# A narrower wait ahead of the key projection, later row statistics, and a rearranged head in a cross-attention and FFN kernel

## The chip, the cores and the metric

One core of a Trainium2 chip. The metric is the device time of one execution in microseconds; the kernel before has a median of 263.31 us over 3 runs (263.28, 263.31, 264.36). Smaller is better. Engines are called TensorE (PE in the profile, with PEld for its weight loads), VectorE (DVE), ScalarE (ACT), GpSimd (POOL) and SyncE (SP).

## The reference, cut to what matters

Four sequences of 256 rows of 128 values attend to contexts of 512 rows of 96 values, with 16 heads of 64; then one feed-forward layer with 512 hidden values (the router's weight is set to 1 for expert 0, so only that expert counts).

```
xn  = layernorm(x)
q, k, v = xn @ Wq, ctx @ Wk, ctx @ Wv          # 16 heads of 64
attn = softmax(q k^T / 8)                      # per head, 256 x 512
x   = x + (attn v) @ Wo + bo
t   = layernorm(x)
y   = t + relu(t @ w1[0] + b1[0]) @ w2[0] + b2[0]
out = x + layernorm(y) * gamma + beta
```

## The kernel before, in words

Work is cut into 32 units: unit u is batch u // 8 and head pair u % 8. A unit needs scores of 256 queries against 512 keys for two heads, that is four tiles of 128x512, one in each `score_bank`. The other four PSUM banks are `ptr_lo` and `ptr_hi` (transposed probabilities of the lower and upper 64 queries of a tile, and many other things in turn), `proj_bank` (keys) and `pv_bank` (products with the values, and pieces of the values).

Each engine has its own instruction list, written out by hand, with semaphores between them. The order in which a unit u passes through the engines:

- TensorE (`block.tensor`, loop over u): `transpose_probs(u, 0)`, `scores(u + 1)`, `transpose_probs(u, 1)`, `times_values(u - 1)`, `project_q(u + 2)` into `ptr_lo`, then a wait for `hi_kept >= 2u + 2`, then the unit's extra work that writes `ptr_hi` (transposes of x, output projection, hidden layer, second layer, each in certain units), `project_k(u + 3)` into `proj_bank`, and a piece of the values into `pv_bank`. Projections and scores are done as three products of high and low halves (`three`, lines 682 to 686).
- VectorE: the copy of `ptr_hi` to `probsT` (`keep_transposed`, line 557, raises `hi_kept`), the row maxima of `scores(u + 1)` (`row_max`, line 542), the low halves of keys and queries (`keep_k_lo`, `keep_q_lo`), the reciprocals of the row sums (`row_rden`, line 547), and the residuals and normalisations of the rows of the batch before (`residual`, `norm2`, `finish_y`).
- ScalarE: exponentials (`exp_tile`, line 399, with the row sums), the copy of `ptr_lo` to `probsT` (line 405, raises `lo_kept`), the high halves of keys and queries, the copies of values (`keep_values`, line 395, raises `v_kept`).
- GpSimd: the normalisation of the probabilities, four of 128x512 a unit (`norm`, line 256), the splitting of weights and contexts in high and low halves, and small row work. It can't start one before the `row_rden` of the same tile.

`hi_kept` counts VectorE's copies, two a unit: the first of unit u brings it to 2u + 1, the second to 2u + 2. TensorE may write `ptr_hi` again once the second is done. In units 11, 19 and 27 (`TT_SLOT`) the rows of the batch before are normalised by `norm2` on VectorE and transposed by `transpose_t` into `ptr_hi`. In unit 29 the second layer of batch 2 is computed into `proj_bank` and `finish_y` adds it and takes its statistics.

Ahead of the loops stands a head: it loads, normalises the first rows, makes the first keys, queries and value pieces, and casts the weights as they arrive (`high_half` on ScalarE, `low_half` on GpSimd).

Of the kernel before, what the change touches and what calls it, by code (L numbers as in the profile page):

```python
# [13 lines left out]
def xattn_ffn_kernel(nc, x, ctxT, Wq, Wk, Wv, Wo, bo, w1, b1T, w2, b2, gamma, beta, out):  # L14
# [18 lines left out]
    with ExitStack() as ctx:  # L33
# [78 lines left out]
        wv_rest_hi, wk_rest_hi, wq_rest_hi = sem("wv_rest_hi"), sem("wk_rest_hi"), sem("wq_rest_hi")  # L112
# [110 lines left out]
        def _(pool):  # L223
# [84 lines left out]
            low_half(ctx_lo[:, 0:NK], ctx_sb[:, 0:NK], ctx_hi[:, 0:NK], ctx_hi_made, ctx_lo_made)  # L308
            low_half(wv_lo[:, lower], wv_sb[:, lower], wv_hi[:, lower], wv_hi_made, wv_lo_made)
            low_half(wk_lo[:, lower], wk_sb[:, lower], wk_hi[:, lower], wk_hi_made, wk_lo_made)  # L310
            low_half(wq_lo[:, lower], wq_sb[:, lower], wq_hi[:, lower], wq_hi_made, wq_lo_made)

# [4 lines left out]
            for u in range(UNITS):  # L317
                b, p = divmod(u, PAIRS)
                fb = b - 1

                if u == 1:
                    low_half(wv_lo[:, upper], wv_sb[:, upper], wv_hi[:, upper], wv_rest_hi, wv_rest)
                if u == 2:
                    low_half(wq_lo[:, upper], wq_sb[:, upper], wq_hi[:, upper], wq_rest_hi, wq_rest)
                if u == 3:
                    split_ctx(1)
                if u == 4:
                    normalise_x(1)
                if u == 5:
                    split_ctx(2)  # L330
                if u == 6:
                    normalise_x(2)
                if u == 7:
                    x_and_bias()
                if u == 13:
                    normalise_x(3)
                if u == 14:
                    split_ctx(3)
                if fb >= 0 and p == 2:
                    rstd2(fb, 0)  # L340
                if fb >= 0 and p == 3:
                    rstd2(fb, 1)
                if fb >= 0 and p == 4:
                    biases_of_rows(fb, 0)
                    biases_of_rows(fb, 1)
                if fb >= 0 and p == 7:
                    rstd3(fb)
                if u + 1 < UNITS:
                    norm(u + 1, 0)
                    norm(u + 1, 1)  # L350
                if u + 1 < UNITS:
                    norm(u + 1, 2)
                    norm(u + 1, 3)
                if fb >= 0 and p == 7:
                    finish_rows(fb)
                if b >= 2 and p == 0:
                    store_rows(b - 2)
# [10 lines left out]
        def _(act):  # L368
# [69 lines left out]
            keep_values(0, 0, 0, ptr_hi)  # L438
            exp_tile(0, 2)
            keep_values(1, 0, 1, proj_bank)  # L440
            exp_tile(0, 3)

            for u in range(UNITS):
# [9 lines left out]
                if u == 0:  # L453
                    high_half(wv_hi[:, upper], wv_sb[:, upper], ld_wv[1], wv_rest_hi)
                    high_half(wq_hi[:, upper], wq_sb[:, upper], ld_wq[1], wq_rest_hi)
                if 0 < u and u + 2 < UNITS:
                    keep_k_hi(u + 2)
                if more:
                    exp_tile(u + 1, 0)
                if u == 0:  # L460
                    keep_k_hi(2)
# [7 lines left out]
                if more and not rows_slot:  # L469
# [5 lines left out]
                if u + 2 < UNITS:  # L475
                    keep_q_hi(u + 2)
                if u in XT_SLOTS:
                    keep_xT_hi(XT_SLOTS[u])
                if u == 0:
                    keep_values(3, 0, 3, ptr_hi)  # L480
# [24 lines left out]
        def _(dve):  # L505
# [70 lines left out]
            def finish_y(fb):  # L576
                dve.wait_ge(tb2_made, fb * TT + TT)
                dve.wait_ge(y_done, fb + 1)
                if fb > 0:
                    dve.wait_ge(y_centred, fb)  # L580
                nc.vector.tensor_tensor(y_sb[:, :, :], y_bank(fb)[:, 0:NQ].rearrange("p (t d) -> p t d", t=TT),
                                        tb2[:, :, :], ALU.add).then_inc(y_made, 1)
                dve.wait_ge(y_made, fb + 1)
# [12 lines left out]
            keep_k_lo(1, ptr_lo)  # L596
            row_max(0, 0)
# [4 lines left out]
            keep_q_lo(1, pv_bank)  # L602
# [3 lines left out]
            for u in range(UNITS):  # L606
# [9 lines left out]
                if u == 0:  # L616
                    keep_transposed(0, 1)
# [3 lines left out]
                if 0 < u and u + 2 < UNITS:  # L621
                    keep_k_lo(u + 2)
                if more:
                    row_rden(u + 1, 0)
                if u == 0:
                    keep_k_lo(2)
                if more:
                    row_max(u + 1, 2)
                    row_rden(u + 1, 1)
                if u > 0:  # L630
                    keep_transposed(u, 1, ptr_hi if more else score_bank[3])
# [3 lines left out]
                if u + 2 < UNITS:  # L635
# [11 lines left out]
                if has_second_layer(u):  # L647
                    finish_y(fb)
# [32 lines left out]
        def _(pe):  # L681
# [127 lines left out]
            pe.wait_ge(ctx_lo_made, 1)  # L809
            pe.wait_ge(wv_lo_made, 1)  # L810
            value_piece(0, 0, 0, ptr_hi)
            value_piece(0, 0, 1, proj_bank)

            for u in range(UNITS - 1):
                b, p = divmod(u, PAIRS)
                fb = b - 1
                if u == 0:

                    pe.wait_ge(k_lo_made, 2)
                    pe.wait_ge(v_kept, 1)  # L820
                else:
# [4 lines left out]
                    if u < 3:  # L826
                        pe.wait_ge(v_kept, 3 + u)
# [22 lines left out]
                else:  # L850

                    pe.wait_ge(wk_lo_made, 1)
                    pe.wait_ge(v_kept, 2)
                    project_k(2)
                    pe.wait_ge(q_lo_made, 2)
                    value_piece(0, 0, 2, pv_bank)
                if u + 2 < UNITS:
# [3 lines left out]
                    if u + 2 == 4:  # L861
                        pe.wait_ge(wq_rest, 1)
# [4 lines left out]
                pe.wait_ge(hi_kept, 2 * u + 2)  # L867
                if u == 0:
                    value_piece(0, 0, 3, ptr_hi)
# [19 lines left out]
                if u + 3 < UNITS:  # L889
# [6 lines left out]
                    project_k(u + 3)  # L896
                if fb >= 0 and p == TT_SLOT:
                    transpose_t(fb, ptr_hi)
# [99 lines left out]
```

## Time and profile before

| | before |
|---|---|
| median of runs | 263.31 us |
| profiled execution | 264.34 us |
| its span, first to last instruction | 262.5 us |
| mean granted TensorE clock | 0.990 |
| TensorE busy | 250.0 us (95%) |
| ScalarE busy | 195.9 us (75%) |
| VectorE busy | 188.0 us (72%) |
| GpSimd busy | 176.7 us (67%) |

The profile is one execution. Start and duration are in microseconds from the start of the span. A matmul's duration is modelled and overlaps the next one's, so the step from start to start says more than the duration. The bracket behind a row is the idle time of that engine ahead of it and who ended it; "issue" means that nothing in the profile did.

### The profile page before, as it was taken

The numbers are of one execution on the slowest core, as the hardware profiler recorded it, in microseconds if no ns is written. First come the engines' busy times: TensorE is split into PE (matmuls) and PEld (weight loads), VectorE is DVE, ScalarE is ACT, GpSimd is POOL, SyncE is SP. The second block draws the span as 40 slices with busy tenths as digits, with TensorE's granted clock in tenths as the row PEclk, the third lists the DMA queues.
The fourth block names the chain that finished last, engine by engine and source line by source line (L and its number), as shares of the span: only waits on it lengthen the run. The fifth ranks groups of instructions, "written<-read, shape, count | busy, mean of one in ns | idle before, by whom it ended". The sixth has DMA issues, their size and how long they took to land.

```text
span 262.5 us, 6451 instructions
## 1 busy us (share of the span) xinstructions
PE 250.0 (95%) x2474; PEld 184.4 (70%) x2474; DVE 188.0 (72%) x471; ACT 195.9 (75%) x483; POOL 176.7 (67%) x215
## 2 busy tenths in 40 slices
PE   7878999999999999999999999999999999998973
PEld 3456777777777767777777777777777786775863
DVE  1687778787787777667788767668877667677234
ACT  3788888888886868886887767896888657976320
POOL 1847888989767548787678448666588456864742
PEclk9999999999999999999999999999999999999987
DMA  6950000000000000000000000000000000000000
GB/s 173 262 168 0 2 2 0 2 2 1 2 0 2 1 4 0 2 0 2 2 0 22 0 4 1 2 0 2 2 0 24 0 2 1 2 0 4 18 5 20
DMA packets 5582, 4.87 MB, mean 19 GB/s; under 512 B 496, under 2 KB 4592, under 8 KB 5552
## 3 DMA queue, kind: packets, MB, share of 16 engines
q1 hardware_dynamic: 5440, 4.26, 6.2%
q8 instruction: 20, 0.33, 0.5%
q10 hardware_dynamic: 112, 0.20, 0.4%
q14 instruction: 10, 0.08, 0.1%
HBM read 3.93 MB, written 0.52 MB: 17 GB/s over the span
## 4 chain that ended last, share of the span: by engine, by line
PE 83%; DVE 9%; ACT 3%; DMA 2%; issue 1%; POOL 1%; POOLq 0%; DVEq 0%
PE pv_bank L760 19%; PE score_bank L730 16%; PE ptr_lo L747 11%; PE ptr_hi L766 5%; PE proj_bank L684 4%; PE ptr_lo L684 3%; DVE negmax L542 3%; PE proj_bank L686 3%; PE proj_bank L685 3%; PE pv_bank L684 2%; PE pv_bank L686 2%; PE pv_bank L685 2%; PE ptr_hi L781 2%; DMA x_sb<-in_x 2%; PE ptr_hi L789 2%
## 5 line engine op out<-in xcount | busy, mean ns | idle before, releaser
L256 POOL TENSOR_TENSOR probs<-probs,rden 128x512 f32<-128x512 f32 x125 | 127.7, 1040 | 62.4 <-DVE rden L547 58.5
L399 ACT ACTIVATE probs<-score_bank,negmax 128x512 f32<-128x512 f32 x128 | 87.9, 687 | 15.8 <-DVE negmax L542 14.1
L542 DVE TENSOR_REDUCE negmax<-score_bank 128x1 f32<-128x512 f32 x128 | 84.4, 681 | 1.0 <-PE score_bank L730 0.3
L557 DVE COPY probsT<-ptr_hi 128x512 f32<-128x512 f32 x63 | 42.9, 682 | 27.8 <-PE ptr_hi L747 27.3
L760 PE MATMUL pv_bank<-probsT,values 128*64 128x256 f32 x496 | 60.4, 385 | 0.0
L747 PEld LDWEIGHTS ptr_lo<-ident,probs 64*128 64x128 f32 x504 | 38.1, 138 | 18.0 <-issue 13.0
L747 PE MATMUL ptr_lo<-ident,probs 64*128 64x64 f32 x504 | 42.8, 225 | 2.2 <-DVE probs L552 1.0
L760 PEld LDWEIGHTS pv_bank<-probsT,values 128*64 128x64 f32 x496 | 32.8, 136 | 15.7
L747 PE MATMUL ptr_hi<-ident,probs 64*128 64x64 f32 x504 | 42.9, 225 | 0.0
L405 ACT ACTIVATE probsT<-ptr_lo 128x512 f32<-128x512 f32 x63 | 37.4, 593 | 3.3 <-PE ptr_lo L747 2.4
L747 PEld LDWEIGHTS ptr_hi<-ident,probs 64*128 64x128 f32 x504 | 38.1, 138 | 0.0
L547 DVE RECIPROCAL rden<-den 128x1 f32<-128x1 f32 x128 | 20.3, 158 | 21.7 <-ACT probs L399 17.9
L395 ACT ACTIVATE values<-pv_bank 128x512 f32<-128x512 f32 x28 | 16.8, 599 | 22.5 <-PE pv_bank L686 22.4
L730 PE MATMUL score_bank<-k_hi,q_hi 64*128 64x512 f32 x128 | 28.2, 434 | 0.6 <-ACT probs L399 0.3
L730 PE MATMUL score_bank<-k_hi,q_lo 64*128 64x512 f32 x128 | 25.5, 392 | 0.0
L399 ACT ACTIVATION_READ_ACCUMULATOR probs<-score_bank,negmax 128x1 f32 x128 | 25.4, 199 | 0.0
L730 PE MATMUL score_bank<-k_lo,q_hi 64*128 64x512 f32 x128 | 25.3, 388 | 0.0
L523 DVE TENSOR_TENSOR k_lo<-proj_bank,k_hi 128x512 fp32r<-128x512 f32 x31 | 21.1, 682 | 1.0 <-ACT k_hi L391 1.0
L391 ACT ACTIVATE k_hi<-proj_bank 128x512 fp32r<-128x512 f32 x31 | 18.5, 595 | 1.1 <-PE proj_bank L706 0.6
L684 PE MATMUL proj_bank<-ctx_hi,wk_hi 96*128 96x512 f32 x30 | 15.0, 500 | 0.6 <-DVE probsT L557 0.6
L730 PEld LDWEIGHTS score_bank<-k_hi,q_hi 64*128 64x128 f32 x128 | 12.5, 188 | 2.7 <-ACT probs L399 0.7
L684 PEld LDWEIGHTS ptr_lo<-xnT_hi,wq_hi 128*128 128x128 f32 x30 | 5.6, 186 | 12.1 <-issue 11.2
(157 smaller groups left out, 382.2 us busy)
## 6 DMA issues: line engine op xcount, KB each, us to landing
ctx_sb<-in_ctxT SPq DMA_DIRECT2D x1, 576.0 KB, 8.5
wq_sb<-in_Wq SPq DMA_DIRECT2D x2, 256.0 KB, 5.4
wo_sb<-in_Wo SPq DMA_DIRECT2D x1, 512.0 KB, 9.5
w_sb<-in_w SPq DMA_DIRECT2D x2, 256.0 KB, 7.5
wk_sb<-in_Wk SPq DMA_DIRECT2D x2, 192.0 KB, 5.4
wv_sb<-in_Wv SPq DMA_DIRECT2D x2, 192.0 KB, 5.6
x_sb<-in_x SPq DMA_DIRECT2D x1, 384.0 KB, 6.9
out<-out_sb SPq DMA_DIRECT2D x3, 128.0 KB, 2.3
```

The source lines that it names most:

```text
L256: nc.gpsimd.tensor_tensor(probs[:, u % 2, i, :], probs[:, u % 2, i, :], rden[:, u % 2, i:i + 1].to_broadcast([P, NK]), ALU.mult).then_inc( ...
L391: nc.scalar.activation(k_hi[:, u % 3, :], src[:, :], ACT.Copy).then_inc(k_hi_made, 1)
L399: nc.scalar.activation(probs[:, u % 2, i, :], score_bank[i][:, :], ACT.Exp, bias=negmax[:, u % 2, i:i + 1], accum_out=den[:, u % 2, i:i + ...
L405: nc.scalar.activation(probsT[:, u % 2, :, :, cols(2 * qt, DH)], src[:, :].rearrange("k (h t q) -> k h t q", h=2, t=KT), ACT.Copy).then_in ...
L523: nc.vector.tensor_tensor(lo, full, hi.bitcast(F32), ALU.subtract).then_inc(s_made, 1)
L542: nc.vector.tensor_reduce(negmax[:, u % 2, i:i + 1], score_bank[i][:, :], AX_X, ALU.max, negate=True).then_inc(maxed, 1)
L547: nc.vector.reciprocal(rden[:, u % 2, i:i + 1], den[:, u % 2, i:i + 1]).then_inc(rden_made, 1)
L557: nc.vector.tensor_copy(probsT[:, u % 2, :, :, cols(2 * qt + 1, DH)], src[:, :].rearrange("k (h t q) -> k h t q", h=2, t=KT)).then_inc(hi_ ...
L684: nc.tensor.matmul(dst, w_hi, m_hi, start=True, stop=False)
L730: ins = nc.tensor.matmul(score_bank[2 * qt + h][:, :], qq[r, s, q], kk[r, s3, :], start=(term == 0), stop=(term == 2))
L747: ins = nc.tensor.transpose(dst[:, cols(h * KT + kt, DH)], probs[r, u % 2, 2 * qt + h, cols(kt, P)], ident[r, r])
L760: ins = nc.tensor.matmul(pv_bank[cols(h, DH), 0:NQ], values[:, kt, c:c + DH], probsT[:, u % 2, h, kt, :], start=(kt == 0), stop=(kt == KT ...
```

## The change

- TensorE waits for `hi_kept >= 2u + 2` only in units where something is written to `ptr_hi` right behind it; in the units of `TT_SLOT` the wait goes behind `project_k`, ahead of `transpose_t`.
- VectorE's copy of the second transposes goes ahead of the reciprocal of the second tile (in unit 0 too, where it stood right behind the first two maxima).
- `finish_y` is split in `keep_y` and `stats_of_y`. For batch 2 they move from the end of unit 29 to unit 30: `keep_y` behind the first two maxima, `stats_of_y` to the end.
- Head: `project_k(2)` goes right behind `scores(0)`; value pieces 0 to 3 go to `ptr_lo`, `pv_bank`, `pv_bank`, `pv_bank` instead of `ptr_hi`, `proj_bank`, `pv_bank`, `ptr_hi`; `keep_q_lo(1)` goes ahead of the first maxima; the order on ScalarE in unit 0 follows.
- The casts of the upper halves of `Wv` and `Wq` go from ScalarE to GpSimd: the first in the head, the second in front of the subtraction in unit 2.

```diff
 # GpSimd
             low_half(ctx_lo[:, 0:NK], ...)
+            low_half(wk_lo[:, lower], ...)
             low_half(wv_lo[:, lower], ...)
-            low_half(wk_lo[:, lower], ...)
             low_half(wq_lo[:, lower], ...)
+            pool.wait_ge(ld_wv[1], 16)
+            nc.gpsimd.tensor_copy(wv_hi[:, upper], wv_sb[:, upper]).then_inc(wv_rest_hi, 1)
...
                 if u == 2:
-                    low_half(wq_lo[:, upper], wq_sb[:, upper], wq_hi[:, upper], wq_rest_hi, wq_rest)
+                    pool.wait_ge(ld_wq[1], 16)
+                    split(wq_hi[:, upper], wq_lo[:, upper], wq_sb[:, upper], wq_rest, 0)
 # ScalarE
             exp_tile(0, 1)
-            keep_values(0, 0, 0, ptr_hi)
             exp_tile(0, 2)
-            keep_values(1, 0, 1, proj_bank)
+            keep_values(0, 0, 0, ptr_lo)
+            keep_values(1, 0, 1)
             exp_tile(0, 3)
...
                 keep_transposed(u, 0)
-                if u == 0:
-                    high_half(wv_hi[:, upper], wv_sb[:, upper], ld_wv[1], wv_rest_hi)
-                    high_half(wq_hi[:, upper], wq_sb[:, upper], ld_wq[1], wq_rest_hi)
-                if 0 < u and u + 2 < UNITS:
+                if u + 2 < UNITS:
                     keep_k_hi(u + 2)
                 if more:
                     exp_tile(u + 1, 0)
-                if u == 0:
-                    keep_k_hi(2)
...
-                if more and not rows_slot:
+                if more and u > 0 and not rows_slot:
                     exp_tile(u + 1, 2)
...
                     keep_q_hi(u + 2)
+                if u == 0:
+                    exp_tile(1, 2)
                 if u in XT_SLOTS:
                     keep_xT_hi(XT_SLOTS[u])
                 if u == 0:
-                    keep_values(3, 0, 3, ptr_hi)
+                    keep_values(3, 0, 3)
 # VectorE
-            def finish_y(fb):
+            def keep_y(fb):
...
+            def stats_of_y(fb):
                 dve.wait_ge(y_made, fb + 1)
...
             keep_k_lo(1, ptr_lo)
+            keep_q_lo(1, pv_bank)
             row_max(0, 0)
             row_max(0, 1)
             row_max(0, 2)
             first_norm(0)
             first_norm(1)
-            keep_q_lo(1, pv_bank)
...
                     row_max(u + 1, 1)
-                if u == 0:
-                    keep_transposed(0, 1)
+
+                if u + 2 == UNITS:
+                    keep_y(LAST - 1)
                 if fb >= 0 and p == TT_SLOT:
                     norm2(fb, 0)
                     norm2(fb, 1)
-                if 0 < u and u + 2 < UNITS:
+                if u == 0:
+                    row_rden(1, 0)
+                if u + 2 < UNITS:
                     keep_k_lo(u + 2)
-                if more:
+                if more and u > 0:
                     row_rden(u + 1, 0)
-                if u == 0:
-                    keep_k_lo(2)
                 if more:
                     row_max(u + 1, 2)
+                keep_transposed(u, 1, ptr_hi if more else score_bank[3])
+                if more:
                     row_rden(u + 1, 1)
-                if u > 0:
-                    keep_transposed(u, 1, ptr_hi if more else score_bank[3])
+                if u == 0:
+                    keep_q_lo(2)
                 if more:
                     row_max(u + 1, 3)
                     row_rden(u + 1, 2)
-                if u + 2 < UNITS:
+                if 0 < u and u + 2 < UNITS:
                     keep_q_lo(u + 2)
...
-                if has_second_layer(u):
-                    finish_y(fb)
+                if has_second_layer(u) and fb < LAST - 1:
+                    keep_y(fb)
+                    stats_of_y(fb)
+                if u + 2 == UNITS:
+                    stats_of_y(LAST - 1)
 # TensorE
             pe.wait_ge(ctx_lo_made, 1)
+            pe.wait_ge(wk_lo_made, 1)
+            project_k(2)
             pe.wait_ge(wv_lo_made, 1)
-            value_piece(0, 0, 0, ptr_hi)
-            value_piece(0, 0, 1, proj_bank)
+            pe.wait_ge(k_lo_made, 2)
+            value_piece(0, 0, 0, ptr_lo)
+            pe.wait_ge(q_lo_made, 2)
+            value_piece(0, 0, 1, pv_bank)
...
-                    if u < 3:
-                        pe.wait_ge(v_kept, 3 + u)
+                    if u == 2:
+                        pe.wait_ge(v_kept, 5)
...
-                    pe.wait_ge(wk_lo_made, 1)
                     pe.wait_ge(v_kept, 2)
-                    project_k(2)
-                    pe.wait_ge(q_lo_made, 2)
                     value_piece(0, 0, 2, pv_bank)
...
-                        pe.wait_ge(wq_rest, 1)
+                        pe.wait_ge(wq_rest, 2)
...
                     project_q(u + 2, ptr_lo)
-                pe.wait_ge(hi_kept, 2 * u + 2)
-                if u == 0:
-                    value_piece(0, 0, 3, ptr_hi)
+                if u == 1 or u in XT_SLOTS or fb >= 0 and (p in OUT_SLOTS or hidden_of(u) or has_second_layer(u)):
+                    pe.wait_ge(hi_kept, 2 * u + 2)
...
                     project_k(u + 3)
+                if u == 0:
+                    pe.wait_ge(v_kept, 3)
+                    value_piece(0, 0, 3, pv_bank)
                 if fb >= 0 and p == TT_SLOT:
+                    pe.wait_ge(hi_kept, 2 * u + 2)
                     transpose_t(fb, ptr_hi)
```

## Rows read from the trace of the kernel before

**Rows 1.** Table by stage: window, length, PE, PEld, DVE, ACT, POOL, granted clock, DMA.

```profile
30.00:63.00 33.00, 33.00 (x348) 23.76 (x347) 27.37 (x69) 29.08 (x73) 29.08 (x33) 1.00 0.01 2
```

**Rows 2.** Timeline of TensorE, unit 2 into unit 3: start, duration, engine, line, instruction.

```profile
34.95 0.28 PE L686 MATMUL ptr_lo<-xnT_hi,wq_lo 128*128 128x256 f32 x1
35.15 0.50 PE L684 MATMUL proj_bank<-ctx_hi,wk_hi 96*128 96x512 f32 x1
35.48 0.39 PE L685 MATMUL proj_bank<-ctx_lo,wk_hi 96*128 96x512 f32 x1
...
36.74 0.27 PE L747 MATMUL ptr_lo<-ident,probs 64*128 64x64 f32 x1
...
38.73 0.21 PE L747 MATMUL ptr_lo<-ident,probs 64*128 64x64 f32 x1
```

**Rows 3.** Timeline of TensorE, unit 0, behind the projection of queries.

```profile
20.47 0.28 PE L686 MATMUL ptr_lo<-xnT_hi,wq_lo 128*128 128x256 f32 x1
20.59 0.40 PE L684 MATMUL ptr_hi<-wv_hi,ctx_hi 96*128 96x512 f32 x1
20.83 0.40 PE L685 MATMUL ptr_hi<-wv_lo,ctx_hi 96*128 96x512 f32 x1
```

**Rows 4.** Timeline of VectorE, unit 2.

```profile
33.52 0.67 DVE L542 TENSOR_REDUCE negmax<-score_bank 128x1 f32<-128x512 f32 x1
34.34 0.16 DVE L547 RECIPROCAL rden<-den 128x1 f32<-128x1 f32 x1
34.42 0.67 DVE L557 COPY probsT<-ptr_hi 128x512 f32<-128x512 f32 x1
```

**Rows 5.** Timeline of TensorE, unit 11.

```profile
98.06 0.28 PE L686 MATMUL ptr_lo<-xnT_hi,wq_lo 128*128 128x256 f32 x1
98.54 0.51 PE L684 MATMUL proj_bank<-ctx_hi,wk_hi 96*128 96x512 f32 x1 [0.20 <-DVE probsT L557]
```

**Rows 6.** Timeline of TensorE, unit 9.

```profile
81.33 0.28 PE L686 MATMUL ptr_lo<-xnT_hi,wq_lo 128*128 128x256 f32 x1
81.53 0.49 PE L766 MATMUL ptr_hi<-wo_sb,attnT 128*128 128x128 f32 x2
```

**Rows 7.** Timeline of GpSimd, units 2 to 7.

```profile
33.68 4.19 POOL L256 TENSOR_TENSOR probs<-probs,rden 128x512 f32<-128x512 f32 x4 [0.97 <-DVE rden L547]
37.82 0.61 POOL L231 CAST ctx_hi<-ctx_sb 96x512 fp32r<-96x512 f32 x1
...
66.73 4.19 POOL L256 TENSOR_TENSOR probs<-probs,rden 128x512 f32<-128x512 f32 x4
```

**Rows 8.** Timeline of all engines, head to the first transposes of unit 1.

```profile
11.40 1.30 POOL L237 TENSOR_TENSOR wq_lo<-wq_sb,wq_hi 128x512 fp32r<-128x512 f32 x1
...
13.44 0.49 DVE L552 TENSOR_SCALAR probs<-probs,rden 128x512 f32<-128x512 f32 x1
...
14.43 0.42 DVE L532 SCALAR_TENSOR_TENSOR q_lo<-pv_bank,q_hi 128x256 fp32r<-128x256 f32 x1
...
19.00 0.60 ACT L391 ACTIVATE k_hi<-proj_bank 128x512 fp32r<-128x512 f32 x1 [0.44 <-PE proj_bank L686]
...
20.14 0.39 PE L684 MATMUL ptr_lo<-xnT_hi,wq_hi 128*128 128x256 f32 x1 [0.49 <-ACT probsT L405]
...
22.92 0.24 PE L747 MATMUL ptr_lo<-ident,probs 64*128 64x64 f32 x1 [0.78 <-ACT values L395]
```

**Rows 9.** The chain that ended last, unit 30: start, length, what.

```profile
237.41 0.57 DVE probsT L557
...
240.75 0.60 DVE probsT L557
...
241.39 1.38 PE proj_bank L766 x10
```

**Rows 10.** Timeline of TensorE, unit 30.

```profile
237.28 0.40 PE L730 MATMUL score_bank<-k_hi,q_lo 64*128 64x512 f32 x2
238.08 0.25 PE L747 MATMUL ptr_lo<-ident,probs 64*128 64x64 f32 x1 [0.41 <-issue]
```

More of the change, by code:

```diff
@@ L111, in xattn_ffn_kernel @@
         wv_hi_made, wv_lo_made = sem("wv_hi_made"), sem("wv_lo_made")
-        wv_rest_hi, wk_rest_hi, wq_rest_hi = sem("wv_rest_hi"), sem("wk_rest_hi"), sem("wq_rest_hi")
+        wv_rest_hi, wk_rest_hi = sem("wv_rest_hi"), sem("wk_rest_hi")
         wv_rest, wk_rest, wq_rest = sem("wv_rest"), sem("wk_rest"), sem("wq_rest")
@@ L308, in _ @@
             low_half(ctx_lo[:, 0:NK], ctx_sb[:, 0:NK], ctx_hi[:, 0:NK], ctx_hi_made, ctx_lo_made)
+            low_half(wk_lo[:, lower], wk_sb[:, lower], wk_hi[:, lower], wk_hi_made, wk_lo_made)
             low_half(wv_lo[:, lower], wv_sb[:, lower], wv_hi[:, lower], wv_hi_made, wv_lo_made)
-            low_half(wk_lo[:, lower], wk_sb[:, lower], wk_hi[:, lower], wk_hi_made, wk_lo_made)
             low_half(wq_lo[:, lower], wq_sb[:, lower], wq_hi[:, lower], wq_hi_made, wq_lo_made)
+            pool.wait_ge(ld_wv[1], 16)
+            nc.gpsimd.tensor_copy(wv_hi[:, upper], wv_sb[:, upper]).then_inc(wv_rest_hi, 1)
             norm(0, 2)
@@ L817, in _ @@
                 if u == 0:
-                    pe.wait_ge(k_lo_made, 2)
                     pe.wait_ge(v_kept, 1)
```

## The prediction

> **What bounds the kernel now.** I read the page first, which has TensorE busy 95% of the span, and then the table by stage, which is sharper: from 30 to 63 us TensorE is busy in all 33.00 us, at a granted clock of 1.00 (the 2.4 GHz level), while VectorE has 27.37, ScalarE 29.08 and GpSimd 29.08 [rows 1]. So in the units (a unit is one of the 32 pairs of heads) only what shortens TensorE's own row of instructions counts. Busy is not the same as full speed, so I next read TensorE's timeline of one ordinary unit, start by start. Start-to-start steps show pauses that "busy" hides.
>
> In unit 2 the last matmul of `project_q` starts at 34.95, the first of `project_k` at 35.15 and its second at 35.48 [rows 2]: 0.53 us for two steps. In unit 0 the same place, a projection onto 256 columns and then three matmuls over 512, runs 20.47, 20.59, 20.83 [rows 3]: 0.36 us. There the wait before the second group had long been met. So the wait `hi_kept >= 2u + 2` costs 0.53 - 0.36 = 0.17 us in unit 2: 0.08 of plain waiting and 0.10 because the first weights come only after it. What it waits for is on VectorE: the copy of `probsT` from `ptr_hi` at 34.42, 0.67 long, over at 35.09 [rows 4], 0.06 ahead of TensorE's start. I compared these starts in all units 2 to 29: the step after the last matmul of `project_q` is 0.16 to 0.21 us in 25 of them and 0.47 to 0.48 in units 11, 19 and 27, where two row normalisations stand ahead of that copy; one of each kind is in [rows 2, 5].
>
> Two stages are not bound by TensorE: the head (up to 23 us), where it waits for copies, and the end of unit 30, where the chain goes through VectorE; I read them last, below.
>
> **The wait and the earlier copy, units 1 to 29.** Two edits act together. (a) `hi_kept` is no longer waited for ahead of `project_k` in units 2, 3, 4, 6, 7, 15, 23, 24 (nothing writes `ptr_hi` there), and in 11, 19, 27 it moves behind `project_k`. (b) On VectorE the copy goes ahead of `row_rden(u+1, 1)`. The maximum before it starts at 33.52 and ends at 34.19; the reciprocal, which waits for ScalarE's exponential, is at 34.34, the copy at 34.42 [rows 4]. So the copy can begin at 34.19 and end at 34.86, 0.23 earlier. TensorE wants its next weights at 34.95, so 17 units that keep the wait (5, 8, 9, 10, 12, 13, 14, 16, 17, 18, 20, 21, 22, 25, 26, 28, 29) should find it met too, by some 0.03 to 0.09 us.
>
> - Eight units without the wait: two-step totals 0.53 to 0.55, less 0.36, 0.18 each, 1.4 us.
> - Units 11, 19, 27: 98.06 to 98.54 is 0.48 [rows 5] against 0.12, and the exposed weight load adds 0.10 as in unit 2: 0.46 each, 1.4 us. `transpose_t` then waits, but `project_k` covers it: it ends 0.7 us after the old stall began, and the copy (over at 98.48 now) is done by then. Without that cover the 0.3 us would return.
> - The 17 kept units: 81.33 to 81.53 [rows 6] against 0.12 saves at least 0.08 each (1.4 us). The exposed weight load can't be read there, since the following matmuls are merged; if it is as in unit 2, it is 0.18 (3.0 us). I take 0.14, 2.4 us, nearer to unit 2's row, which is the same wait.
> - Unit 1 keeps the wait and has 0.13 over the 0.36: 0.1 us.
>
> What is late next? The reciprocal now runs behind the copy, about 0.4 us later than at 34.34, and GpSimd's second normalisation waits for it. GpSimd starts its four at 33.68 and takes 4.19, some 1.05 each [rows 7], so the second would start at 34.9 or 35.0 instead of 34.7 and end at 36.0, against TensorE's transposes at 36.74 [rows 2], which come 0.18 earlier: 0.5 us left. The fourth ends near 38.1 instead of 37.87, needed at 38.73 less 0.18: 0.4 us left. Over units 4 to 8 GpSimd has almost no idle time (the four at 66.73 begin without any) [rows 7]; carrying its load against a shorter unit, I find about 0.2 us left at the tightest, in unit 8. So I charge nothing, but the cover is thin.
>
> **The two casts.** ScalarE loses two, GpSimd gets both; its cast of 96x512 takes 0.61 [rows 7]. The one in unit 2 adds about 0.7 ahead of the four at 33.68, which had 0.97 idle before them [rows 7]: hidden, with 0.3 to spare; uncovered it would cost 0.4. The one in the head follows `wq_lo`, 11.40 to 12.70 [rows 8], and ends near 13.3, where GpSimd idles until the first `norm`.
>
> The Trainium skill, "SBUF — State Buffer", section "Who interferes with whom", speaks against this move: VectorE and GpSimd share one port pair, and a VectorE `tensor_scalar` in its two-port mode and a GpSimd instruction shut each other out for a whole instruction. The place would be VectorE's normalisation at 13.44 [rows 8]. No row before shows a cast beside it. From the rows, cast over at 13.3 and normalisation at 13.44, they miss each other by 0.1 us and the sum has nothing for it; had they met, at most one cast, 0.6 us, would stand in the head.
>
> **The head.** `project_k(2)` moves behind the first scores, where TensorE idles anyway, so ScalarE no longer waits 0.44 for it at 19.00 [rows 8]; the first two value pieces go to `ptr_lo` and `pv_bank`; `keep_q_lo(1)` moves from 14.43 [rows 8] to before the first maxima, which frees 0.4 us ahead of the last maximum. Against it, the first transposes now write `ptr_lo` and so wait for ScalarE's copy of value piece 0, which stands behind a third exponential: I put them 0.2 us later. Walking on: the fourth exponential comes 0.37 earlier, the second transposes 0.3 earlier. ScalarE, without casts and without that wait, then reaches the copy that releases `project_q(2)` (TensorE idle 0.49 for it, start 20.14) [rows 8] near 18.9 instead of 20.08. The third and fourth value pieces follow without a stall, and unit 1's transposes, at 22.92 after 0.78 of waiting for a value copy [rows 8], are then held by GpSimd's second normalisation instead, near 21.75. That is 1.2 us; the second half of unit 1 waits once more for GpSimd and gains about 1.0. I take 1.1. Bounds: 0.4 (only the idle before `k_hi` goes) and 1.5.
>
> **The end.** `finish_y` of unit 29 is split; its addition moves behind two maxima of unit 30, its statistics to unit 30's end. VectorE's copy at 237.41 stood behind them, and TensorE's transposes at 238.08 waited for it [rows 9, 10]; the last scores start at 237.28 [rows 10] and take a step of 0.23, so the transposes could have begun at 237.51: 0.57. The second copy, 240.75, held `out_project` at 241.39 [rows 9]; the products before it (1.88 in the chain, begun 0.65 behind 238.08) are done at 240.61, so 0.78 more. `y_made`, which `out_project` still needs, comes near 238.7. The sum is 1.35; I take 1.3, as GpSimd's last normalisation then ends within about 0.4 us of being needed.
>
> **Sum.** 1.1 + 0.1 + 1.4 + 1.4 + 2.4 + 1.3 = 7.7 us. The profiled execution took 264.34 (span 262.5 and 1.84 around it), so it would take 256.6; it lies 1.03 above the median of 263.31, for which the forecast is **255.6**.
>
> **Rivals.**
> 1. Less of it arrives: the kept units save only 0.08 each (1.4) and the head 0.4. Then 6.0 us: 257.3. For it: the copy meets the weight load with under 0.1 us of margin.
> 2. The change doesn't do what it says: the pause is one of changing weights, not of the wait. Units 2 to 29 keep 0.53; units 11, 19, 27 give 0.29 each, head and end 2.4: 3.3 us, 260.0. Against it: [rows 3].
> 3. GpSimd sets the pace: its slack is used up and the units stay at their old length; head and end alone, 2.4: 260.9. For it: 66.73 without idle; against it: units from 9 on have more idle.
> 4. The other side: the reciprocal behind the copy. If the second normalisation ends more than 36.74 - 35.8 = 0.93 us later than now, every unit's first transposes wait and units get longer than before. To eat the 2.4 of head and end and 1.3 more, 28 units must each lose 0.13, so from 1.06 us of lateness on it decides: 264.7 and more. My working gives 0.2 to 0.3.
> 5. The port rule of the SBUF page, as a mechanism of this kernel: cast and first normalisation meet, one waits 0.6, part of it covered by the value copy that transposes wait for anyway: 256.0.
>
> **How the numbers follow.** Forecast 0.57, rival 1 0.20, rival 5 0.03, rival 2 0.07, rival 3 0.05, rival 4 0.08, half of it between 0.93 and 1.06 us. A measurement of this kernel can tell about 0.5% (1.3 us) from no change. Faster takes all but rival 4: 0.92; same 0.04, slower 0.04. The range goes from 254.3 (kept units 3.0, head 1.5, end whole) to 259.3 (rival 1 with 2 us of the rest lost), and leaves out rivals 2, 3 and 4.
>
> **What would show it.** After: steps of about 0.12 and 0.24 behind `project_q` in units 2, 3, 4; 0.12 in units 9 and 13; ordinary units near 6.4 us instead of 6.58; `project_k` of unit 11 without a VectorE releaser; unit 1's transposes near 21.8; transposes of unit 30 without idle before them, and `out_project` right behind the products. TensorE waiting for GpSimd's `probs` in units 4 to 8 or 12 would make me wrong towards rival 3 or 4; unchanged 0.33 steps, towards rival 2.

## The result, and the profile after

The changed kernel takes 254.41 us (median of 254.01 to 256.61, 4 runs); the kernel before took 263.84 in the same comparison (263.28 to 264.40, 4 runs). The ratio is 0.966, with a 95% interval of 0.960 to 0.972: faster, by 9.4 us where the prediction had 7.7. It is 1.2 below the forecast of 255.6. The profiled execution took 254.53, with a span of 252.7.

**The units.** First the timeline of TensorE in the kernel after, from the first transposes of the head to unit 30; a step is the difference of two starts.

```profile
15.11 0.28 PE L755 MATMUL ptr_lo<-ident,probs 64*128 64x64 f32 x1 [0.45 <-ACT values L398]
...
19.14 0.38 PE L692 MATMUL ptr_lo<-xnT_hi,wq_hi 128*128 128x256 f32 x1
...
21.91 0.24 PE L755 MATMUL ptr_lo<-ident,probs 64*128 64x64 f32 x1 [0.66 <-POOL probs L256]
...
33.96 0.28 PE L694 MATMUL ptr_lo<-xnT_hi,wq_lo 128*128 128x256 f32 x1
34.08 0.40 PE L692 MATMUL proj_bank<-ctx_hi,wk_hi 96*128 96x512 f32 x1
34.32 0.40 PE L693 MATMUL proj_bank<-ctx_lo,wk_hi 96*128 96x512 f32 x1
...
35.55 0.27 PE L755 MATMUL ptr_lo<-ident,probs 64*128 64x64 f32 x1
...
79.13 0.28 PE L694 MATMUL ptr_lo<-xnT_hi,wq_lo 128*128 128x256 f32 x1
79.25 0.38 PE L774 MATMUL ptr_hi<-wo_sb,attnT 128*128 128x128 f32 x2
...
95.44 0.28 PE L694 MATMUL ptr_lo<-xnT_hi,wq_lo 128*128 128x256 f32 x1
95.55 0.40 PE L692 MATMUL proj_bank<-ctx_hi,wk_hi 96*128 96x512 f32 x1
...
96.26 0.38 PE L782 MATMUL ptr_hi<-ident,t_sb 128*128 128x128 f32 x2
...
230.40 0.40 PE L738 MATMUL score_bank<-k_hi,q_lo 64*128 64x512 f32 x2
...
230.64 0.21 PE L755 MATMUL ptr_lo<-ident,probs 64*128 64x64 f32 x1
...
233.10 1.38 PE L774 MATMUL proj_bank<-wo_sb,attnT 128*128 128x128 f32 x10
```

Unit 2 now steps 0.12 and 0.24 behind `project_q` where [rows 2] had 0.20 and 0.33. Unit 9, which keeps its wait, steps 0.12 instead of 0.20, and its first two matmuls behind the wait take 0.38 together instead of 0.49 [rows 6]; unit 11 steps 0.11 instead of 0.48 [rows 5], and `transpose_t` at 96.26 has no idle time before it. An ordinary unit takes 6.39 us instead of 6.57, from first transposes to first transposes. In unit 30 the transposes follow the last scores by 0.24 instead of 0.80 [rows 10], and `out_project` follows without a wait.

What released those steps is on VectorE. Its timeline in the kernel after (the row at 5.54 is its first work on x, the one at 13.72 the first normalisation of the head):

```profile
5.54 0.49 DVE L513 BATCH_NORM_STATS2 st<-x_sb 128x6 f32<-128x128 f32 x2 [4.14 <-DMA x_sb<-in_x]
...
13.72 0.49 DVE L552 TENSOR_SCALAR probs<-probs,rden 128x512 f32<-128x512 f32 x1
...
32.54 0.67 DVE L542 TENSOR_REDUCE negmax<-score_bank 128x1 f32<-128x512 f32 x1
33.13 0.68 DVE L557 COPY probsT<-ptr_hi 128x512 f32<-128x512 f32 x1
33.73 0.15 DVE L547 RECIPROCAL rden<-den 128x1 f32<-128x1 f32 x1
```

The copy starts 0.59 behind the start of the maximum (0.90 in [rows 4]), ahead of the reciprocal, and is over at 33.81. That is 0.15 before the last matmul of `project_q` starts; in [rows 2, 4] it was over 0.14 after it.

The reciprocal is now last, and GpSimd waits for it. GpSimd's timeline in the kernel after:

```profile
12.97 0.61 POOL L313 CAST wv_hi<-wv_sb 96x512 fp32r<-96x512 f32 x1
...
30.43 0.62 POOL L231 CAST wq_hi<-wq_sb 128x512 fp32r<-128x512 f32 x1
31.13 1.29 POOL L233 TENSOR_TENSOR wq_lo<-wq_sb,wq_hi 128x512 fp32r<-128x512 f32 x1
32.70 1.04 POOL L256 TENSOR_TENSOR probs<-probs,rden 128x512 f32<-128x512 f32 x1 [0.28 <-DVE rden L547]
33.96 3.04 POOL L256 TENSOR_TENSOR probs<-probs,rden 128x512 f32<-128x512 f32 x3 [0.22 <-DVE rden L547]
...
65.06 4.10 POOL L256 TENSOR_TENSOR probs<-probs,rden 128x512 f32<-128x512 f32 x4
```

Its second normalisation starts 0.22 later than it could, and ends at 35.00, 0.55 ahead of the transposes at 35.55. Its idle time ahead of unit 2's four went from 0.97 [rows 7] to 0.28: the cast is hidden. The four at 65.06 begin without idle time, like those at 66.73 in [rows 7].

**The end.** The table by stage shows a part of the gain that stands in none of these edits. Columns as in [rows 1]; the column ahead of the DMA share is the granted clock. First the kernel after, in the units and in the hidden layer of the last rows:

```profile
30.00:63.00 33.00, 33.00 (x357) 24.21 (x355) 27.50 (x67) 29.25 (x73) 30.68 (x36) 1.00 0.01 2
...
244.00:246.00 2.00, 1.34 (x10) 0.96 (x9) 0.99 (x3) 0.90 (x3) 2.00 (x5) 1.00 0.00 0
246.00:248.00 2.00, 2.00 (x20) 2.00 (x20) 0.90 (x3) 0.63 (x2) 0.01 (x1) 1.00 0.00 0
```

Then the same work in the kernel before:

```profile
252.30:254.30 2.00, 1.34 (x9) 0.96 (x8) 0.98 (x3) 0.90 (x3) 1.99 (x5) 0.87 0.00 0
254.30:256.30 2.00, 2.00 (x11) 2.00 (x11) 0.30 (x2) 0.62 (x2) 0.00 (x0) 0.50 0.00 0
256.30:258.30 2.00, 2.00 (x15) 1.90 (x14) 1.01 (x5) 0.00 (x0) 0.00 (x0) 0.78 0.00 0
```

The 2 us from 244.00 and from 252.30 hold the same work, with TensorE busy 1.34 in both. In the next 2 us TensorE did 20 matmuls at 1.00 (2.4 GHz), and before only 11 at 0.50 (1.2 GHz). From the hidden layer of the second rows to the last `y_sb` it is 2.99 us after and 4.54 before. So 1.5 us of the difference of these two profiles is TensorE's clock. What TensorE did ahead of the fall does not tell the two apart: its idle stretches there are 0.52, 0.37, 0.29 and 0.37 in both.

**Where the 9.8 us of span went** (start of a unit: its first transposes):

| stage | predicted | seen |
|---|---|---|
| x arrives later (5.54 against 5.23) | none | -0.3 |
| head, counted from x, to the start of unit 2 | 1.1 + 0.1 | 1.3 |
| eight units without the wait | 1.4 | 1.48 |
| units 11, 19, 27 | 1.4 | 1.36 |
| 17 units that keep the wait | 2.4 | 3.1 |
| unit 30 | 1.3 | 1.4 |
| behind unit 31's start: the clock | none | 1.5 |

The first and the last row belong to the single execution: x arrives at 4.98 to 5.67 over the profiles of all kernels here, in no order of kernels, and the last row is taken up below. The rows between them add up to 8.6.

### The profile page after: what moved, and what is told of

It is laid out like the page before. It is cut to its first block, busy times and chain, and to the rows that moved or that the text cites. A ratio compares the mean times of both kernels' runs of the same rounds, so it can differ in the third digit from the quotient of the medians.

```text
span 252.7 us, 6442 instructions
## 1 busy us (share of the span) xinstructions
PE 243.1 (96%) x2474; PEld 181.5 (72%) x2474; DVE 186.9 (74%) x471; ACT 192.4 (76%) x481; POOL 177.9 (70%) x217
## 4 chain that ended last, share of the span: by engine, by line
PE 89%; DVE 4%; DMA 2%; ACT 2%; POOL 1%; issue 1%; POOLq 0%; DVEq 0%
PE pv_bank L768 23%; PE score_bank L738 17%; PE ptr_lo L755 12%; PE ptr_hi L774 4%; PE ptr_lo L692 4%; PE proj_bank L692 3%; PE proj_bank L693 3%; PE proj_bank L694 3%; PE pv_bank L692 2%; PE pv_bank L694 2%; PE pv_bank L693 2%; DMA x_sb<-in_x 2%; PE ptr_hi L755 2%; PE ptr_hi L789 2%; PE ptr_hi L797 1%; PE ptr_lo L693 1%
## 5 line engine op out<-in xcount | busy, mean ns | idle before, releaser
L398 ACT ACTIVATE values<-pv_bank 128x512 f32<-128x512 f32 x30 | 18.0, 600 | 22.3 <-PE pv_bank L694 22.1
L532 DVE SCALAR_TENSOR_TENSOR q_lo<-ptr_lo,q_hi 128x256 fp32r<-128x256 f32 x30 | 12.7, 424 | 4.7 <-ACT q_hi L390 4.5
L738 PEld LDWEIGHTS score_bank<-k_hi,q_lo 64*128 64x128 f32 x128 | 12.3, 184 | 2.5
```

The costliest lines, as they stand in the source:

```text
L738: ins = nc.tensor.matmul(score_bank[2 * qt + h][:, :], qq[r, s, q], kk[r, s3, :], start=(term == 0), stop=(term == 2))
```

## The experiments

All ratios are to the kernel before, run on the same chip in the same comparison. "Step" is always the start-to-start step behind the last matmul of `project_q`.

**Wait and copy order, apart and together.** e1_narrow is the kernel before with only

```diff
-                pe.wait_ge(hi_kept, 2 * u + 2)
+                if u < 2 or u in XT_SLOTS or fb >= 0 and (p in OUT_SLOTS or hidden_of(u) or has_second_layer(u)):
+                    pe.wait_ge(hi_kept, 2 * u + 2)
...
                 if fb >= 0 and p == TT_SLOT:
+                    pe.wait_ge(hi_kept, 2 * u + 2)
                     transpose_t(fb, ptr_hi)
```

> The kernel before with the narrower wait alone (units from 2 on; the copy stays behind the reciprocal). Theory (the pause behind project_q is the wait for VectorE's copy): the 8 units without the wait lose 0.17 us each, units 11, 19 and 27 lose 0.46 each, the other 17 keep their step of 0.20: 2.7 us less than before, and none of it in the kept units. Rival (the pause belongs to the change of weights): the eight units keep 0.53 for two steps, units 11, 19 and 27 lose 0.29: 0.9 us less. Second rival (another wait takes its place at the unit's end): steps as in the theory, but unit lengths stay at 6.57.

Measured: 260.39, ratio 0.988 [0.984, 0.992]. TensorE's timeline in units 2 and 9:

```profile
34.97 0.28 PE L686 MATMUL ptr_lo<-xnT_hi,wq_lo 128*128 128x256 f32 x1
35.09 0.40 PE L684 MATMUL proj_bank<-ctx_hi,wk_hi 96*128 96x512 f32 x1
...
80.40 0.28 PE L686 MATMUL ptr_lo<-xnT_hi,wq_lo 128*128 128x256 f32 x1
80.60 0.60 PE L766 MATMUL ptr_hi<-wo_sb,attnT 128*128 128x128 f32 x3
```

Without the wait the step is 0.12, with it still 0.20. Weights change in both, so the pause is the wait's, not the change of weights: rival 2 is out. By the start of unit 30 it has gained 2.84 (2.7 expected), nothing of it in the kept units. Unit 30 gains 0.78 more, because its own wait, ahead of `out_project`, is gone too; no expectation had that.

e2_copy is the kernel before with only the copy ahead of the reciprocal:

```diff
                 if more:
                     row_max(u + 1, 2)
-                    row_rden(u + 1, 1)
                 if u > 0:
                     keep_transposed(u, 1, ptr_hi if more else score_bank[3])
+                if more:
+                    row_rden(u + 1, 1)
```

> The kernel before with the copy ahead of the reciprocal alone; TensorE waits in every unit as before. Theory: the copy ends 0.15 to 0.25 us ahead of the last matmul of project_q plus a step, so all 25 ordinary and kept units find the wait met and lose 0.17 each (4.3 us), units 11, 19 and 27 lose under 0.1 each: 4.3 to 4.6 us less than before. Rival (the reciprocal's lateness reaches TensorE through GpSimd): units as long as before or longer, no gain.

Measured: 257.74, ratio 0.978 [0.976, 0.980]. The step is 0.12 in all 25 units outside 11, 19 and 27; there it stays at 0.41, as TensorE's timeline in unit 11 shows:

```profile
96.36 0.28 PE L687 MATMUL ptr_lo<-xnT_hi,wq_lo 128*128 128x256 f32 x1
96.77 0.50 PE L685 MATMUL proj_bank<-ctx_hi,wk_hi 96*128 96x512 f32 x1
```

4.7 us are gained by unit 30. So the copy alone meets the wait in every unit from 1 to 29 but those three, the eight included. Unit 30 gains 0.54 more; `out_project` still waits 0.16 for the copy there.

e3_units has both edits.

> The kernel before with both, the narrower wait and the earlier copy, without the head and the end. Theory: in the eight ordinary units either one is enough, so the gains don't add: 25 x 0.17 + 3 x 0.46 = 5.7 us less than before, not 2.7 + 4.4 = 7.1. Rival (each removes a pause of its own): 7.1 us.

Measured: 256.14, ratio 0.974 [0.970, 0.979]; 6.05 us by unit 30's start. Apart they gave 2.84 and 4.7, together less than the sum by 1.5: in the eight units either edit does all of it. What the narrower wait gives over the copy is units 11, 19, 27 and, as long as `finish_y` stands in unit 29, 0.24 in unit 30 (0.78 against e2's 0.54).

**Is a wait that is met free?** e6_wait_all is the kernel after with the wait back everywhere:

```diff
-                if u == 1 or u in XT_SLOTS or fb >= 0 and (p in OUT_SLOTS or hidden_of(u) or has_second_layer(u)):
+                if u > 0:
                     pe.wait_ge(hi_kept, 2 * u + 2)
...
                 if fb >= 0 and p == TT_SLOT:
-                    pe.wait_ge(hi_kept, 2 * u + 2)
                     transpose_t(fb, ptr_hi)
```

> The changed kernel with the wait for the copy again in every unit from 1 on, ahead of project_k, while the copy stays early. Theory: the copy is over 0.15 us ahead of the last step of project_q in ordinary units, so the wait is met there and costs nothing; only units 11, 19 and 27 get their stall back, 0.3 to 0.5 each, 1.0 to 1.4 us slower than the changed kernel. Rival (a wait costs something even when it is met): 11 units slower by 0.1 or more, 2 us and more.

Measured: 256.04, ratio 0.973 [0.969, 0.977]. TensorE's timeline in units 2 and 11:

```profile
34.06 0.28 PE L694 MATMUL ptr_lo<-xnT_hi,wq_lo 128*128 128x256 f32 x1
34.18 0.40 PE L692 MATMUL proj_bank<-ctx_hi,wk_hi 96*128 96x512 f32 x1
...
95.54 0.28 PE L694 MATMUL ptr_lo<-xnT_hi,wq_lo 128*128 128x256 f32 x1
95.95 0.50 PE L692 MATMUL proj_bank<-ctx_hi,wk_hi 96*128 96x512 f32 x1
```

With the wait in place unit 2 steps 0.12 all the same, and ordinary units take 6.39. Unit 11 is back at 0.41, and the three units at 7.07 to 7.16 instead of 6.67: 1.3 us in all, as the theory has it. A met wait costs nothing that these rows show.

**How thin is GpSimd's cover?** e11_late_rden moves the reciprocal of the second tile in the kernel after one more instruction back:

```diff
                 keep_transposed(u, 1, ptr_hi if more else score_bank[3])
-                if more:
-                    row_rden(u + 1, 1)
                 if u == 0:
+                    row_rden(1, 1)
                     keep_q_lo(2)
                 if more:
                     row_max(u + 1, 3)
+                if more and u > 0:
+                    row_rden(u + 1, 1)
+                if more:
                     row_rden(u + 1, 2)
```

> The changed kernel with the reciprocal of the second tile behind the fourth maximum, 0.6 us later still, in units from 1 on. In the changed kernel GpSimd's second normalisation ends 0.58 us ahead of the transposes in ordinary units, 0.34 in units 12, 20 and 28, and 0.8 to 2.3 in others. Theory (this slack is what covers the later reciprocal): the first go to nothing, within 0.1 us a unit, units 11, 19 and 27 get 0.2 to 0.4 longer, the others nothing; 1 to 2.5 us slower in all. Rival (GpSimd's order has room elsewhere, its four run late without TensorE waiting): no change, under 0.3 us. A loss of 0.6 in every unit would be 18 us, which would mean that there was no slack at all.

Measured: 258.58 (257.24 to 259.87), ratio 0.983 [0.977, 0.989], 3.1 us lost by unit 30, where 1 to 2.5 were expected. GpSimd's timeline in unit 2:

```profile
32.39 1.04 POOL L256 TENSOR_TENSOR probs<-probs,rden 128x512 f32<-128x512 f32 x1 [0.28 <-DVE rden L547]
34.25 3.04 POOL L256 TENSOR_TENSOR probs<-probs,rden 128x512 f32<-128x512 f32 x3 [0.81 <-DVE rden L547]
```

The second normalisation waits 0.81 instead of 0.22, 0.59 more. An ordinary unit loses 0.15 to 0.19, so 0.4 of the lateness was covered. The 0.55 seen ahead of the transposes (the expectation has 0.58) is not all slack: where TensorE does wait for GpSimd, it starts 0.14 to 0.15 behind the end that GpSimd's row gives, and 0.55 - 0.14 is that 0.4. I had counted the handover as slack, so the expected loss was too small. One more instruction of VectorE is already over the edge: rival 4's mechanism is real, its place is 0.4 us further than the change went.

**The end of unit 30.** e4_end is the kernel before with only `finish_y` split and moved (`keep_y` behind unit 30's first two maxima, `stats_of_y` to its end), as in the change.

> The kernel before with the second layer's addition and statistics of batch 2 moved into unit 30, and nothing else. Theory: unit 30 gets 0.6 us shorter at its second transposes (the output projection still waits for the second copy, which is also earlier): 1.2 to 1.4 us at unit 31's start. If the end of the program also depends on the clock that TensorE is granted there, the whole may differ from that by up to 1.5 us either way, with the granted clock of the last 10 us as its mark. Rival: GpSimd's last normalisation takes the place, and unit 31 starts less than 0.7 us earlier.

Measured: 262.52, ratio 0.9955 [0.994, 0.997]. Unit 30 gains 0.86, not 1.2 to 1.4. TensorE's timeline there:

```profile
237.59 0.21 PE L754 MATMUL ptr_lo<-ident,probs 64*128 64x64 f32 x1
...
240.60 1.16 PE L773 MATMUL proj_bank<-wo_sb,attnT 128*128 128x128 f32 x8 [0.47 <-DVE probsT L557]
```

The transposes follow the last scores (237.36) by 0.23 where they took 0.80 [rows 10], so 0.57 is gained there as predicted; but `out_project` still waits 0.47 for VectorE's second copy, which here stands behind the reciprocal as before. What takes that rest away, e6_wait_all shows: it has the split and the earlier copy, and the wait is back in unit 30. Its timeline there, of VectorE and TensorE:

```profile
233.71 0.68 DVE L557 COPY probsT<-ptr_hi 128x512 f32<-128x512 f32 x1
...
234.47 1.38 PE L774 MATMUL proj_bank<-wo_sb,attnT 128*128 128x128 f32 x10
```

The copy is over at 234.39, `out_project` starts without a wait, and unit 30 takes 7.64, as in the kernel after (7.65). So the split and the earlier copy together give the whole 1.4. The narrower wait takes the same wait out of the way in e1 (0.78, without the split); the split with the narrower wait but without the earlier copy was not run.

**The head.** e5_head is the kernel after with the wait, the copy order of units 1 to 31 and `finish_y` of before.

> The changed head alone, with the units and the end as before. Theory: unit 1 and unit 2 start 1.0 to 1.3 us earlier against the arrival of x than before, the units keep 6.57, so 1.0 to 1.3 us less. Rival: the units behind it are held by the same copies and reach unit 3 no earlier than before, 0.

Measured: 261.67, ratio 0.996 [0.993, 0.999]. Unit 2 starts 1.33 earlier, counted from x, and the lead stays to unit 30.

**A cast beside a normalisation.** In the kernel after they do not meet: GpSimd's cast is over at 13.58 and VectorE's normalisation starts at 13.72. e9_cast_beside makes them meet:

```diff
             pool.wait_ge(ld_wv[1], 16)
+            pool.wait_ge(rden_made, 1)
             nc.gpsimd.tensor_copy(wv_hi[:, upper], wv_sb[:, upper]).then_inc(wv_rest_hi, 1)
```

> The changed kernel with GpSimd's cast of the upper half of Wv held back until VectorE's first reciprocal, so that it starts beside VectorE's first normalisation (a tensor_scalar of 128x512 from and to SBUF, 0.49 us alone). Theory of the prediction's sum (they don't meet, nothing is charged) says nothing of this; the port rule of the Trainium skill, SBUF page, section Who interferes with whom, says that the one that issues second waits for the whole of the other: either the normalisation takes 0.9 to 1.1 us by the record, or starts as late, or the cast does. In time: the first transposes wait for ScalarE's copy anyway, 0.2 us behind the normalisations, so 0 to 0.4 us more, within the noise. Rival: both run side by side at 0.49 and 0.61, no change of any row.

Measured: 254.46, ratio 0.968 [0.963, 0.972], not to be told from the kernel after. The timeline of GpSimd and VectorE:

```profile
13.46 0.49 DVE L553 TENSOR_SCALAR probs<-probs,rden 128x512 f32<-128x512 f32 x1
13.55 0.86 POOL L314 CAST wv_hi<-wv_sb 96x512 fp32r<-96x512 f32 x1 [0.92 <-DVE rden L548]
...
14.05 0.64 DVE L553 TENSOR_SCALAR probs<-probs,rden 128x512 f32<-128x512 f32 x1
```

The cast starts 0.09 behind the first normalisation and takes 0.86 instead of 0.61; that normalisation keeps its 0.49. The second one starts while the cast still runs and takes 0.64 instead of 0.49. So the later of the two is stretched each time, by 0.25 and 0.15, where they overlap by 0.40 and 0.36. TensorE loses nothing by it: its first transposes start 0.06 behind the end of ScalarE's value copy, against 0.05 in the kernel after. (Counted from x they come 0.12 later, but so does ScalarE's first exponential, ahead of the cast.)

The Trainium skill, "SBUF — State Buffer", section "Who interferes with whom", says that a VectorE instruction in its two-port mode and a GpSimd instruction shut each other out, and that whichever issues first holds the shared ports for its whole instruction. The trace agrees in which of the two is delayed; the delays are less than the overlaps, and in which mode the normalisations ran the trace does not show.

**TensorE's clock at the end.** e7_after_warm is the kernel after with eight small matmuls into a free bank, in the two idle stretches of the last rows; e8_before_warm is the kernel before with the same.

```diff
+            def keep_warm():
+                for _ in range(2):
+                    nc.tensor.matmul(score_bank[0][:, 0:P], ones[:, 0:P], ones[:, 0:P], start=True, stop=True)
...
+                keep_warm()
                 pe.wait_ge(t_made, LAST * TT + t + 1)
...
+                keep_warm()
                 pe.wait_ge(tT_kept, LAST + t + 1)
```

> The changed kernel with 8 small matmuls of ones (128x128) into an idle bank where TensorE waits for the last rows (2 ahead of each of the two transposes of t, 2 ahead of each hidden layer). Theory (the part of the gain beyond the prediction, 1.5 us behind unit 31's start, is the granted clock at the end): TensorE is granted 1.00 to its last matmul in every run; times 254.0 to 254.6 and no run near 256.6. Rival (the spread between runs comes from elsewhere, the loads for example): the same spread, and 0.1 to 0.4 us more for the added work.

> The kernel before with the same 8 small matmuls at the end. Theory: the stretch from 253.9 to 258.3, at clock 0.50 to 0.78 in the profile of before, gets 1.4 to 1.5 us shorter, so 1.0 to 1.5 us less than runs of before that had the low clock, and nothing less than runs that had not. Rival: no change, or 0.2 us slower.

Measured: e7 254.82 (254.05 to 255.05), ratio 0.968 [0.964, 0.972]; e8 262.97 (262.38 to 263.64), ratio 0.999 [0.997, 1.002]. The table by stage of e8, where the kernel before had 0.50:

```profile
254.00:256.00 2.00, 2.00 (x20) 2.00 (x20) 0.99 (x4) 0.62 (x2) 0.00 (x0) 1.00 0.00 0
```

The clock holds, but the median does not move: e8 is 1.1 us and more below the runs of before that took 264.1 or longer, and level with the others, as its theory says. e7 is 0.4 above the kernel after; its profile reaches unit 2 already 0.3 later, counted from x, so the added matmuls need not be the cause. Both fit if only some executions lose the clock at the end. 36 runs of the kernel before, from three comparisons, list their mean clock: 17 of them, at 0.999 and above, took 262.35 to 263.32; 12, at 0.996 to 0.998, took 263.03 to 263.69; 7, at 0.990, took 264.1 to 264.8. The profile of before, at 0.990 and 264.34, was one of the last kind. Of the 45 runs of the changed kernel and the experiments without added matmuls 9 are at 0.990 or 0.989, so 16 of 81 in all. So the 1.5 us at the end goes with the single execution, not with the change. Of the 18 runs with added matmuls (e7, e8, e10) none is. At 16 in 81, none in 18 would come by chance about once in 50 times, and the profiles of e4_end and e5_head hold 1.00 to the last matmul without them; that the added matmuls keep the clock is likely, not shown. Compared at 0.996 and above, the medians are 263.03 (29 runs of before) and 254.28 (3 runs): 8.75 us.

**A last version.** e10_head_end is the kernel after with `keep_warm`, with the reciprocal of unit 1's second tile ahead of VectorE's copy in unit 0, and with the exponential of unit 1's fourth tile ahead of ScalarE's last value copy.

```diff
+                if u == 0:
+                    row_rden(u + 1, 1)
                 keep_transposed(u, 1, ptr_hi if more else score_bank[3])
-                if more:
+                if more and u > 0:
                     row_rden(u + 1, 1)
...
                 if u == 0:
+                    exp_tile(1, 3)
                     keep_values(3, 0, 3)
...
-                if more:
+                if more and u > 0:
                     exp_tile(u + 1, 3)
```

> The changed kernel with three small moves that its trace points to: in unit 0 the reciprocal of the second tile ahead of the copy (GpSimd's second normalisation holds the first transposes of unit 1 for 0.66 us), the fourth exponential of unit 1 ahead of the copy of the last value piece, and the 8 small matmuls at the end that keep TensorE's clock. Theory: unit 1 starts 0.5 to 0.6 us earlier and its second half 0.3, so 0.3 us from unit 2 on, and no run at the low clock at the end: median 253.8 to 254.4, below the changed kernel's 254.4 with its spread to 256.6. Rival: unit 1 is then held by the second copy or by the fourth normalisation, 0 gained, 254.3 to 255.

Measured: 254.27 (253.95 to 254.95), ratio 0.966 [0.963, 0.969]; it can't be told from the kernel after. TensorE's timeline in unit 1:

```profile
23.44 0.24 PE L758 MATMUL ptr_lo<-ident,probs 64*128 64x64 f32 x1 [0.44 <-POOL probs L256]
```

Counted from x, the first half of unit 1 starts 0.59 earlier, and the second half then waits 0.44 for GpSimd's fourth normalisation: 0.1 is left of it at unit 2.

## Why the prediction was right, and where it missed

- **Bound, and where the pause lies.** Right: e1 shows the wait as its cause and 0.12 and 0.24 as what is left without it.
- **Eight units, 1.4; units 11, 19, 27, 1.4.** Right in size: 1.48 and 1.36. The cover by `project_k` held. That the eight need the narrower wait was wrong: e2 gives them the same by the earlier copy.
- **17 kept units, 2.4.** This is the term that was mis-sized: 3.1, at the upper bound. I took 0.14 between a bound of 0.08, the waiting alone, and 0.18, with the first weights exposed. They gained 0.12 to 0.23. The exposed weights are the part that was set too low. In unit 9 the first two matmuls behind the wait take 0.38 together instead of 0.49, so the first weights cost some 0.10 there as in unit 2, beside the 0.08 of waiting; the three units that go on with transposes of x gained least, 0.12 to 0.13. The copy's margin was also larger than the 0.03 to 0.09 worked out: VectorE starts an instruction some 0.60 behind the one before, not behind its full 0.67.
- **GpSimd's cover.** Right that it holds. In ordinary units the second normalisation ends 0.55 ahead of the transposes, 0.5 predicted, and 0.4 of that can be used (e11). The tightest place is not unit 8, for which 0.2 was predicted and which has 0.55. It is units 12, 20 and 28 (0.33 for the second normalisation, 0.23 for the fourth, with the handover of 0.14 still to come off) and unit 1, where TensorE waits.
- **The casts.** Hidden, both; the 0.1 by which cast and normalisation were to miss each other is 0.14.
- **The head, 1.1.** 1.3 to unit 2. The chain went as worked out: first transposes 0.14 later (0.2 predicted), `project_q(2)` at 18.83 counted from x (18.9), unit 1 held by GpSimd at 21.60 (21.75). Unit 1's own 0.1 did not come: its 0.15 went into waiting for GpSimd.
- **The end, 1.3.** Right in size, 1.4. The split gives the 0.57 at the transposes (e4). The 0.78 at `out_project` needs the second copy out of the way, and the prediction does not say which edit does that: by e6 the earlier copy does, and the wait that went from unit 30, which the prediction leaves out of its list, does it too in e1. My expectation for e4 put both on the split and was wrong: 0.86.
- **The sum.** 8.6 us by the rows where 7.7 stood; of the 0.9 more, 0.7 are the kept units. The rest of the 9.4 is the draw of single executions: by their times two of the four runs of before (264.36, 264.40) and one of the four after (256.61, at 0.990) lost the clock at the end, and the median of before falls halfway between its two kinds. The prediction did not look at that, although it took the median and not the profiled time for its forecast.
- **The range.** The measured 254.41 lies 0.1 inside its lower end of 254.3, and that is luck. The terms named for that end (head 1.5, kept units 3.0, the end whole at 1.35) and the others of the sum (0.1, 1.4, 1.4) add up to 8.75, which gives 254.6 from 263.31. By its own sum the range would have ended above the measured time.

Rival 1 is out: the kept units gave 0.12 to 0.23 each and the head 1.3. Rivals 2, 3 and 4 are out by e1, the 6.39 of ordinary units, and the second normalisation that is 0.4 within its cover. Rival 5's meeting did not take place, and cost TensorE nothing where e9 brought it about. Not settled is why only some executions lose the clock at the end.

## What to carry to other kernels

A wait is worth what its late arrival costs, plus the weight load that it exposes (0.08 and 0.10 here). One that is met cost nothing in these rows, so it paid as much to make the releaser earlier as to remove the wait. When an instruction moves behind another, work out the slack of whoever waits for it, and take the handover off that slack first: here 0.55 us shown was 0.4 usable. Before comparing two profiles of a kernel, compare their clock in its last stages, or part of the difference is the draw of one execution.

## What the runs showed of the hardware

- TensorE's granted clock at the end varies by itself from run to run: 16 of 81 runs at a mean of 0.990 or 0.989 against 0 of 18 with eight small matmuls in the idle stretches; in the profiles, 1.5 us between 0.50 and 1.00, behind idle stretches of TensorE that are the same and no longer than 0.52.
- VectorE's recorded 0.67 for a maximum of 128x512 is followed by the next start 0.59 to 0.60 later.
- From the recorded end of GpSimd's normalisation to TensorE's start, where it waits for that: 0.14 to 0.15 us.
- Of a GpSimd cast and two VectorE normalisations that overlapped it by 0.40 and 0.36 us, the later one was stretched each time, by 0.25 and 0.15; the first normalisation kept its 0.49.
